# A block-quantised feed-forward layer: rounding by adding and subtracting a scaled number, with input and product groups interleaved on VectorE

### What is the reference?

```python
_GRID = jnp.array([0.0, 0.5, 1.0, 1.5, 2.0, 3.0, 4.0, 6.0], dtype=jnp.float32)
_MID = jnp.array([0.25, 0.75, 1.25, 1.75, 2.5, 3.5, 5.0], dtype=jnp.float32)
def fp4_quant_dequant(x):
    shape = x.shape
    xb = x.reshape(shape[:-1] + (shape[-1] // BLOCK, BLOCK))
    scale = jnp.max(jnp.abs(xb), axis=-1, keepdims=True) / 6.0
    scale = jnp.maximum(scale, jnp.float32(1e-12))
    xn = xb / scale
    idx = jnp.searchsorted(_MID, jnp.abs(xn))
    q = _GRID[idx] * jnp.sign(xn) * scale
    return q.reshape(shape)
def fp4_linear(x, w):
    return jnp.einsum('bsk,nk->bsn', fp4_quant_dequant(x), fp4_quant_dequant(w))
gate = fp4_linear(x, w_gate)      # 128 -> 352
y = fp4_linear(x, w_up)           # 128 -> 352
h = jax.nn.silu(gate) * y
return fp4_linear(h, w_down)      # 352 -> 128
```

### Which lines change?

The comparisons with seven middles, and the Abs and Sign ahead of them, give way to one number per value, made by ScalarE: |y| times 2^22 - 2^12. VectorE adds the larger of it and a fixed number to y and subtracts it again, so that the rounding of the sum leaves y on the grid. The quantising has seven steps instead of thirteen or fourteen, all on VectorE save that number. Tokens are quantised in four groups instead of at once: the first inside the normalisation, and group r+1 in round r, its steps alternating with those of the hidden values of group r-1, and the products of group r placed between them. The hidden values get two buffers; the copy of a group's turned tokens goes, the matrix products read the turned tokens directly; ScalarE makes all copies out of PSUM of tokens and hidden values. The weights use the same seven steps, one in each round of the cross attention.

```diff
-Q_V = ["amax", "scale", "rscale", "ay", "a7", "a6", "a5", "b4", "b3", "b2", "b1", "q", "signed", "out"]
-Q_A = ["abs", "sign"]
+QUANT = ["amax", "scale", "rscale", "y", "sum", "round", "out"]
...
+BELOW = 1.0 - 2.0 ** -22
+NEAR = 1.25
+FAR = 2.0 ** 22 - 2.0 ** 12
...
+def quant_vector(c, q, step, src, dst):
...
+    if step == "amax":
+        return nc.vector.tensor_reduce(q.scale[:, :], blocks(src), AX.X, ALU.max, apply_absolute_value=True)
+    if step == "scale":
+        return nc.vector.tensor_scalar(q.scale[:, :], q.scale[:, :], 1.0 / 6.0, 1e-12, ALU.mult, ALU.max)
+    if step == "rscale":
+        return nc.vector.reciprocal(q.rscale[:, :], q.scale[:, :])
+    if step == "y":
+        return nc.vector.scalar_tensor_tensor(out=blocks(q.y[:, :]), in0=blocks(src), scalar=BELOW, in1=wide(q.rscale),
+                                              op0=ALU.mult, op1=ALU.mult)
+    if step == "sum":
+        return nc.vector.scalar_tensor_tensor(out=q.y[:, :], in0=q.far[:, :], scalar=NEAR * FAR, in1=q.y[:, :], op0=ALU.max, op1=ALU.add)
+    if step == "round":
+        return nc.vector.scalar_tensor_tensor(out=q.y[:, :], in0=q.far[:, :], scalar=NEAR * FAR, in1=q.y[:, :], op0=ALU.max,
+                                              op1=ALU.subtract)
+    return nc.vector.scalar_tensor_tensor(out=blocks(dst), in0=blocks(q.y[:, :]), scalar=-1.0, in1=wide(q.scale), op0=ALU.mult, op1=ALU.mult)
...
+def quant_scalar(c, q):
+    return c.nc.scalar.activation(q.far[:, :], q.y[:, :], ACT.Abs, scale=FAR)
...
-        hh, hq = s.sb("hh", [P, 4, I]), s.sb("hq", [P, 4, I])
+        hh, hq = s.sb("hh", [P, 2, 4, I]), s.sb("hq", [P, 4, I])
...
         @block.tensor
...
+            turn_tokens(0)
+            products(0, 0)
+            products(0, 1)
+            for r in range(G + 1):
+                if r < G:
+                    products(r, 2)
+                    products(r, 3)
+                if r < G - 1:
+                    turn_tokens(r + 1)
+                if r >= 1:
+                    turn_hidden(r - 1)
+                if r < G - 1:
+                    products(r + 1, 0)
+                    products(r + 1, 1)
+                if r >= 1:
+                    result(r - 1)
...
         @block.vector
...
+            ln_vector(c, dve, V, A, PE, None, n1, between={"xn0": first_tokens})
+            for r in range(G + 2):
+                quantising, ahead_, hidden_ = 1 <= r <= G, r < G - 1, r < G
+                for step, after in (("amax", ()), ("scale", ()), ("rscale", ()), ("y", (0, 1)), ("sum", (2,)), ("round", (3,))):
+                    if quantising:
+                        hidden(step, r - 1)
+                    if ahead_:
+                        tokens(step, r + 1)
+                    if step == "y" and r >= 2:
+                        dve.wait_ge(*PE.at(f"out_{r - 2}"))
+                        xs = c.x[:, 4 * (r - 2):4 * (r - 2) + 4, :].rearrange("p i d -> p (i d)")
+                        nc.vector.tensor_tensor(xs, ps[:, 7, :], xs, ALU.add).then_inc(V.did(f"x_{r - 2}"), 1)
+                    for j in after if hidden_ else ():
+                        product(r, j)
+                if ahead_:
+                    tokens("out", r + 1)
+                if quantising:
+                    hidden("out", r - 1)
...
         @block.scalar
...
+            for r in range(G + 1):
+                if r >= 1:
+                    act.wait_ge(*V.at(f"hy_{r - 1}"))
+                    quant_scalar(c, qh).then_inc(A.did(f"hfar_{r - 1}"), 1)
+                if r < G - 1:
+                    far_tokens(r + 1)
+                if r < G:
+                    silu(r, 2)
+                    silu(r, 3)
+                if r < G - 1:
+                    copy_tokens(r + 1)
+                if r >= 1:
+                    for k in range(IC):
+                        act.wait_ge(*PE.at(f"hT{k}_{r - 1}"))
...
+                        nc.scalar.copy(hT[0:wide_[k], k, :], ps[0:wide_[k], 4 + k, :]).then_inc(A.did(f"hT{k}_{r - 1}"), 1)
+                if r < G - 1:
+                    silu(r + 1, 0)
+                    silu(r + 1, 1)
```

More of the change, by code:

```diff
@@ L157, with ln_vector @@
 LN_P = ["ln_PT0", "ln_PT1", "ln_PT2", "ln_PT3"]
-def ln_vector(c, dve, V, A, PE, tp, n=None):
+def ln_vector(c, dve, V, A, PE, tp, n=None, between=None):
     nc, n = c.nc, n or Norm(c)
-    g = n.tag
+    g, between = n.tag, between or {}
     def measured(i):
@@ L187, in normalised @@
         last.then_inc(V.did(f"{g}_xn{i}"), 1)
+        if f"xn{i}" in between:
+            between[f"xn{i}"]()
     measured(0)
@@ L2685, in __init__ @@
         self.scale, self.rscale = s.sb(f"{tag}_scale", [P, n]), s.sb(f"{tag}_rscale", [P, n])
-        self.ay, self.sign = (s.sb(f"{tag}_{k}", [P, n * BLK]) for k in ("ay", "sign"))
-        self.a, self.b = s.sb(f"{tag}_a", [P, n * BLK]), s.sb(f"{tag}_b", [P, n * BLK])
-def quant_vector(c, dve, q, V, A, tag, t, src, dst):
+        self.y, self.far = s.sb(f"{tag}_y", [P, n * BLK]), s.sb(f"{tag}_far", [P, n * BLK])
+BELOW = 1.0 - 2.0 ** -22
+NEAR = 1.25
+FAR = 2.0 ** 22 - 2.0 ** 12
+def quant_vector(c, q, step, src, dst):
     nc = c.nc
@@ L2746, in quantised_ffn @@
     wide_ = [P, P, rest]
+    G = NT // 4
     with Stage(c, name) as s:
@@ L2762, in quantised_ffn @@
[L2762 to L2765, removed]
-        n1 = Norm(c, turned=False)
-        flat = lambda m: m[:, :, :].rearrange("p i k -> p (i k)")
@@ L2768, in quantised_ffn, with v_round @@
-        block = s.block()
[L2770 to L2775, removed]
+        n1 = Norm(c, turned=False)
+        cut = n1.V.index("ln_xn0") + 1
+        def v_round(r):
+            H, X, h = 1 <= r <= G, r < G - 1, r < G
+            return ([f"hamax_{r - 1}"] * H + [f"xamax_{r + 1}"] * X + [f"hscale_{r - 1}"] * H + [f"xscale_{r + 1}"] * X +
+                    [f"hrscale_{r - 1}"] * H + [f"xrscale_{r + 1}"] * X + [f"hy_{r - 1}"] * H + [f"xy_{r + 1}"] * X +
+                    [f"x_{r - 2}"] * (r >= 2) + [f"h0_{r}", f"h1_{r}"] * h +
+                    [f"hsum_{r - 1}"] * H + [f"xsum_{r + 1}"] * X + [f"h2_{r}"] * h + [f"hround_{r - 1}"] * H + [f"xround_{r + 1}"] * X +
+                    [f"h3_{r}"] * h + [f"xout_{r + 1}"] * X + [f"hout_{r - 1}"] * H)
@@ new lines, in quantised_ffn @@
+        V = Steps(s.sem("vector_steps"), (1, ["wgT", "wdT"] + n1.V[0:cut] + [f"x{n}_0" for n in QUANT] + n1.V[cut:] +
+                                          [n for r in range(G + 2) for n in v_round(r)]))
+        A = Steps(s.sem("scalar_steps"), (1, ["wuT"] + n1.A[0:n1.A.index("ln_xn0") + 1] + ["xfar_0"] + n1.A[n1.A.index("ln_xn0") + 1:] +
+                                          ["xT_0", "silu0_0", "silu1_0"] +
+                                          [n for r in range(G + 1) for n in [f"hfar_{r - 1}"] * (r >= 1) + [f"xfar_{r + 1}"] * (r < G - 1) +
+                                           [f"silu2_{r}", f"silu3_{r}"] * (r < G) + [f"xT_{r + 1}"] * (r < G - 1) +
+                                           [f"hT{k}_{r - 1}" for k in range(IC)] * (r >= 1) + [f"silu0_{r + 1}", f"silu1_{r + 1}"] * (r < G - 1)]))
@@ new lines, in quantised_ffn @@
+        PE = Steps(s.sem("tensor_steps"), (1, ["wgT", "wuT", "wdT", "xT_0", "gu0_0", "gu1_0"] +
+                                           [n for r in range(G + 1) for n in [f"gu2_{r}", f"gu3_{r}"] * (r < G) + [f"xT_{r + 1}"] * (r < G - 1) +
+                                            [f"hT{k}_{r - 1}" for k in range(IC)] * (r >= 1) + [f"gu0_{r + 1}", f"gu1_{r + 1}"] * (r < G - 1) +
+                                            [f"out_{r - 1}"] * (r >= 1)]))
+        flat = lambda m: m.rearrange("p i k -> p (i k)")
@@ L2786, in _, with turn_tokens @@
             last.then_inc(PE.did("wdT"), 1)
[L2787 to L2790, removed]
+            def turn_tokens(g):
+                if g >= 3:
+                    pe.wait_ge(*V.at(f"x_{g - 3}"))
+                pe.wait_ge(*V.at(f"xout_{g}"))
                 for j in range(4):
-                    last = nc.tensor.transpose(ps[:, 6 + i % 2, P * j:P * j + P], xq[:, 4 * i + j, :], c.ident[:, :])
-                last.then_inc(PE.did(f"xT{i}"), 1)
@@ L2795, in body @@
[L2795 to L2813, removed]
-                    for k in range(IC):
[L2815 to L2828, removed]
@@ L2830, in _, with products @@
-            rounds(pe, body)
+                    last = nc.tensor.transpose(ps[:, 7, P * j:P * j + P], xq[:, 4 * g + j, :], c.ident[:, :])
+                last.then_inc(PE.did(f"xT_{g}"), 1)
+            def products(g, j):
+                if j >= 2:
+                    pe.wait_ge(*V.at(f"h{j - 2}_{g}"))
+                else:
+                    pe.wait_ge(*A.at(f"xT_{g}"))
+                    if g > 0:
+                        pe.wait_ge(*V.at(f"h{j + 2}_{g - 1}"))
+                    else:
+                        pe.wait_ge(*V.at("wdT"))
+                for m in (0, 1):
```

(153 more changed lines are left out.)

32 lines of the change are left out of this document (1 added, 31 removed).

### What does the profiler show before the change?

How to read it: one execution, slowest core, us unless ns; L and a number is a source line. 1 busy time by engine, 2 the same in 40 slices (tenths; PEclk the granted TensorE clock), 3 DMA queues, 4 the chain that set the end, 5 groups by cost and what they waited for, 6 DMA issues and landing times. The chain is left out here.

```text
span 2855.8 us, 74657 instructions
## 1 busy us (share of the span) xinstructions
PE 2523.7 (88%) x31148; PEld 1704.0 (60%) x31148; DVE 1949.7 (68%) x6311; ACT 1417.2 (50%) x2641; POOL 432.9 (15%) x304
## 2 busy tenths in 40 slices
PE   7997844898999999999999999999969998998543
PEld 5776743555777466666666666666545555675323
DVE  5554423675211588888888888888578885696776
ACT  3442313665333355555555555555479953444421
POOL 1000022540000100000000000000008930664100
PEclk9998977998999899999999999999689999999766
DMA  7980141000000100000100000010012211980000
GB/s 234 330 291 11 53 120 37 10 3 18 15 23 8 55 26 26 26 26 26 37 26 25 26 26 26 26 37 3 10 34 96 96 31 54 345 280 9 2 0 15
DMA packets 73377, 181.16 MB, mean 63 GB/s; under 512 B 12130, under 2 KB 39718, under 8 KB 73009
## 3 DMA queue, kind: packets, MB, share of 16 engines
q1 hardware_dynamic: 72016, 174.52, 18.8%
q0 software_dynamic: 1024, 1.85, 0.2%
HBM read 145.80 MB, written 30.79 MB: 62 GB/s over the span
## 5 line engine op out<-in xcount | busy, mean ns | idle before, releaser
L3284 DVE CUSTOM_DVE_ANT_0 L_xattn_junk<-L_xattn_ps_mx,L_xattn_shift 128x512 f32<-128x512 f32 (+1 forms) x1024 | 544.9, 569 | 140.2 <-issue 138.9
L3355 ACT ACTIVATE L_xattn_pT<-L_xattn_ps_st 128x512 f32<-128x512 f32 x768 | 417.0, 595 | 352.7 <-PE L_xattn_ps_st L3112 231.2
L3127 PE MATMUL L_xattn_ps_mx<-L_xattn_kT,L_xattn_qb 32*128 32x512 f32 (+1 forms) x2048 | 514.2, 554 | 1.2 <-DVE L_xattn_tops L3284 1.2
L3112 PE MATMUL L_xattn_ps_st<-L_xattn_qb,L_xattn_kT 32*128 32x256 f32 (+1 forms) x3328 | 471.7, 383 | 0.0
L3322 DVE TENSOR_TENSOR L_xattn_pT<-L_xattn_pT,L_xattn_capT 128x1024 f32<-128x1024 f32 (+1 forms) x325 | 362.3, 1115 | 18.3 <-ACT L_xattn_pT L3355 15.9
L3112 PEld LDWEIGHTS L_xattn_ps_st<-L_xattn_qb,L_xattn_kT 32*128 32x128 f32 (+1 forms) x3328 | 341.0, 185 | 7.0
L3177 PE MATMUL L_xattn_ps_pv<-L_xattn_pT,L_xattn_v 128*17 128x128 f32 x6656 | 266.9, 279 | 0.0
L3177 PEld LDWEIGHTS L_xattn_ps_pv<-L_xattn_pT,L_xattn_v 128*17 128x17 f32 x6656 | 150.8, 98 | 144.4 <-issue 114.4
L3127 PEld LDWEIGHTS L_xattn_ps_mx<-L_xattn_kT,L_xattn_qb 32*128 32x128 f32 x2048 | 169.4, 185 | 32.0 <-DVE L_xattn_tops L3284 27.2
L3139 PE MATMUL L_xattn_ps_st<-L_xattn_less,L_xattn_ones_b 3*128 3x512 bf16 x768 | 187.6, 390 | 0.4 <-ACT L_xattn_pT L3355 0.4
L3050 POOL TENSOR_TENSOR L_xattn_qb<-ln_sq,L_xattn_four 128x256 f32<-128x256 f32 x32 | 20.5, 642 | 995.3 <-PE L_xattn_ps_st L3112 989.4
(11 more groups left out here) (639 smaller groups left out, 4968.7 us busy)
## 6 DMA issues: line engine op xcount, KB each, us to landing
L_xattn_ctx<-in_ctx SPq DMA_DIRECT2D x64, 768.0 KB
context_turned<-L_xattn_ctxT SPq DMA_DIRECT2D x32, 800.5 KB, 9.5
L_xattn_ctxT<-context_turned SPq DMA_DIRECT2D x32, 800.5 KB, 4.6
L_xattn_rest<-context_turned SPq DMA_DIRECT2D x32, 544.5 KB, 8.9
L_attn_cc<-scratch_rows SPq DMA_DIRECT2D x32, 512.0 KB, 3.7
L_xattn_out_keys<-scratch_q SPq DMA_DIRECT2D x32, 200.1 KB, 9.9
L_ffn_w<-in_L_ffn_w SPq DMA_DIRECT2D x4, 1024.0 KB, 10.5
L_ffn_w<-in_L_ffn_W SPq DMA_DIRECT2D x16, 256.0 KB, 3.1
```

The costliest lines, as they stand in the source:

```text
L3112: last = nc.tensor.matmul(st[0:chunk[j], w % 3, 256 * c2:256 * c2 + 256], kT[n % 3][r:r + 32, P * j:P * j + chunk[j]], qb[n % 3][r:r + 32, ...
L3127: last = nc.tensor.matmul(mx[:, w % 3, to:to + width], qb[n % 3][32 * g:32 * g + 32, 2 * (p % 2):2 * (p % 2) + 2, :].rearrange("p h q -> p ...
L3284: last = nc.vector.tensor_tensor_reduce(out=junk[:, w % 3, to:to + width], in0=mx[:, w % 3, to:to + width], in1=shift[:, k0:k0 + width], s ...
L3355: nc.scalar.activation(pT[b % HELD][:, :, gi, :], st[:, w % 3, :].rearrange("p (c k) -> p c k", c=2), ACT.Exp)\
```

### How long did it take before?

| | |
|---|---|
| median of 3 runs (lowest, highest) | 2854.14 us (2849.26, 2856.76) |
| profiled execution: time, span | 2857.67 us, 2855.8 us |
| busy over the span: PE, DVE, ACT | 88%, 68%, 50% |
| the layer, from its first transposes to the end | 2682.6 to 2855.8 us |
| quantising all tokens | 2693.8 to 2720.7 us |
| one round (Abs of one group to Abs of the next) | 2734.07 to 2762.71 us |
| in it: Abs and Sign on ScalarE | 2.65 us |
| in it: the quantising steps after them | 2736.73 to 2753.35 us |
| in it: the transposes, on the chain of waits | 2.82 us |
| in it: products and output product after them | 2756.22 to 2762.7 us |
| the last output product | 2843.89 to 2849.24 us |

### What was predicted before the run?

It took VectorE's quantising steps, with nothing running beside them, as the last layer's path: 20 us start, rounds of 17, 19, 17 and 14, a 10 us tail and the store, about 105 us, 67 less; 2787 us, between 2770 and 2804.

### Faster or slower?

Change in run time: -2.4%.

The changed kernel takes 2781.93 us (median of 4 runs, 2778.15 to 2786.3) where the kernel before takes 2855.4 us: a ratio of 0.9757, 95% interval 0.9737 to 0.9777, 73.5 us less. The profiled execution took 2781.68 us with a span of 2779.9 us; that of before had 2855.8 us. The last layer, from its first transposes to the end, fell from 173.2 us (2682.6 to 2855.8) to 98.9 us (2681.0 to 2779.9), which is 74.3 of the 75.9 us between the two spans. What lies ahead of it differs by 1.6 us.

The account below looks back on a forecast made before the run.

Parts of the forecast that it names:

- Hidden steps, 19 to 9 us of VectorE a group: Hidden-value quantising: five full-width steps plus reciprocal and scale, 9.0 us against about 19 us, 10 us less in each of four rounds.
- 52 us less VectorE work: Last layer: hidden steps 10 us less in each of four rounds and tokens 12 us less, together 52 us.
- the tokens: Token quantising in the last layer: from 26 us to four groups of about 3.5 us, 12 us less.
- Rounds of 17, 19, 17 and 14 us: Last layer's four rounds, stalls included; a middle round has 15.3 us of VectorE work, where a round took 28.6 us.
- A stall of 2 to 5 us a round: Residual ahead of the products in VectorE's queue waits for TensorE's transposes, gate/up and output products; adds 2 to 5 us.
- The chain on TensorE: Transposes, two gate/up products and the output product, ahead of the residual: about 8 us at the full clock.
- TensorE at its low level: Rival, chance 0.02 for slower: in-order queues and low clock lock waits together, rounds exceed 28.6 us, about 2866 us.
- 20 us to the start of round 1: Last layer's stretch ahead of its first round: about 20 us, given without separate terms.
- The weights save little: Weight steps moved ahead of the last layer save little, as TensorE was busy 40.00 of 40 us there.
- about 105 us: Whole quantised last layer: about 105 us, 67 us less than its 173 us.
- the tail: End of the last layer, behind the four rounds and ahead of the store: 10 us.
- my own expectation for the new order with the old arithmetic, 35 us: Stated for a follow-up run: VectorE paces the rounds, layer about 137 us where it took 173, near 2820 us.

### Why was the prediction right, and which terms were mis-sized?

The main cause: fewer quantising steps on VectorE, which had been on the path with almost nothing beside them. With the new arithmetic alone, in the old order, the last layer went from 171.0 to 124.8 us, 46.2 of the 74.3 us it lost in all. The remaining 28 us come with the new order: VectorE works on tokens and products while TensorE and ScalarE do what it used to wait for. How much of the 28 us is this overlap, how much the copies that moved from VectorE to ScalarE and how much TensorE's higher clock was not separated.

A round, below, is the stretch in which VectorE quantises the hidden values of one of the four groups of 512 tokens.

- **Hidden steps, 19 to 9 us of VectorE a group: right.** In the changed kernel they were 36.0 us for four groups, 9.0 us each. With the new arithmetic alone a group took 10.7 us from its maximum to its output, 1.39 us of it on ScalarE; Abs, Sign and the steps behind them took 19.3 us before.
- **52 us less VectorE work: too small.** It was 60 us (128.1 to 67.8 us busy in the layer). The sum counted steps only. It left out 6.9 us of copies out of PSUM that moved to ScalarE, and that the records of neighbours of different groups overlap. In the other direction, the tokens took 3.9 us a group, where 3.5 us were forecast.
- **Rounds of 17, 19, 17 and 14 us: each 1.5 to 3.1 us too long.** They took 15.0, 17.2, 15.5 and 10.9 us. In a full round VectorE was busy for 14.2 us instead of 15.3 us, because a step of 1.62 us is followed 1.54 us later by one that does not need its result.
- **A stall of 2 to 5 us a round where VectorE adds the layer's output to x (the residual): in the range in two rounds, below it in one, and its cause only in part right.** The chain on TensorE ahead of it took 8.3 us in round 2, where about 8 us were forecast, and VectorE waited 2.9, 4.0 and 1.0 us there in rounds 2, 3 and 4. The forecast had the wait come from the place of this sum in VectorE's queue, ahead of the products. With the sum moved behind the round's last product the 7.9 us were gone there, but VectorE's waits for SiLU and for ScalarE's number rose from 1.4 to 6.1 us, and the layer lost only 1.5 us: by one trace of each kernel, most of the wait lies in the order of TensorE's work, where the last two products of a round stand behind the same output product. The forecast also feared TensorE at its low level. Its mean granted clock was 0.64 to 0.70 in three of the old rounds, where it stood still for the 17 us of steps; in the new rounds 2 to 4 it was 0.89, and its longest pause in round 2 was 3.6 us. The clock that the forecast took from the old rounds was no longer the clock of the new ones.
- **20 us to the start of round 1: too short.** It took 25.3 us from the first transposes. Of these 2.8 us are weight transposes and copies, 13.6 us the normalisation with the first group's steps inside it, and 8.9 us a stretch at a mean clock of 0.80 in which the first group's products took 6.7 us. The forecast gave no terms for its 20 us, so which of them it had too small stays open.
- **The weights save little: right.** With the thirteen old steps put back for the weights alone, the kernel took 2782.55 us against 2781.93 us; TensorE was busy for 112 of 115 us in that stretch with either.

That the total came within about 6 us is in part luck, as errors of both signs met: about 105 us were forecast for the layer and 98.9 us measured. The rounds were 8.4 us shorter than forecast and the start 5.3 us longer; the tail took 9.2 us where 10 us were forecast, and the store 5.8 us. The 2781.93 us lie within 2770 to 2804 us.

The forecast did not separate the two halves, and my own expectation for the new order with the old arithmetic, 35 us, failed. It gained 11.4 us in the layer by itself: Abs stood behind SiLUs that wait for TensorE in ScalarE's queue, and VectorE waited 21 us for it. With Abs moved ahead the layer gained 23.0 us. The new arithmetic asks ScalarE for its number only after four of VectorE's own steps, and waited 0.8 us for it over all hidden groups, in the same place of the queue.

### What carries over to other kernels?

Count the full-width passes of the engine that works while the others wait: taking them away pays nearly their whole length, here 46 us, before any reordering. When another engine's result opens a sequence, look at what stands ahead of it in that engine's queue; an algorithm that needs it later is worth more than one that needs it first. A gain in one part of a long program is read in that part by itself: two ratios to the kernel before that were level (0.9955 and 0.9943) hid 11.6 us between them, and a median 14 us lower stood beside a gain of 1.5 us in the layer.

### What did the runs show of the hardware?

**Neighbours on VectorE overlap if the second does not need the first.** Round 2 of the changed kernel, in order of time (start us, us, engine, line, op):

```profile
2731.09 1.62 DVE L2710 SCALAR_TENSOR_TENSOR L_ffn_qh_y<-L_ffn_qh_far,L_ffn_qh_y 128x1408 f32<-128x1408 f32 x1
2732.63 0.68 DVE L2710 SCALAR_TENSOR_TENSOR L_ffn_qx_y<-L_ffn_qx_far,L_ffn_qx_y 128x512 f32<-128x512 f32 x1
2733.23 0.51 DVE L2881 TENSOR_TENSOR L_ffn_hh<-L_ffn_gate,L_ffn_ps_all 128x352 f32<-128x352 f32 x1
2733.66 1.62 DVE L2712 SCALAR_TENSOR_TENSOR L_ffn_qh_y<-L_ffn_qh_far,L_ffn_qh_y 128x1408 f32<-128x1408 f32 x1
```

and round 4, where each step waits for the one before it, on the chain of waits:

```profile
2759.96 1.62 DVE L_ffn_qh_y L2710
2761.61 1.64 DVE L_ffn_qh_y L2712
...
2763.27 1.64 DVE L_ffn_hq L2714
```

A step of 1.62 us is followed after 1.54 us in the first and after 1.65 us in the second: 0.11 us a step for the dependence and its wait. The Trainium skill's page "VectorE: DVE Perf Modes", section "Two Vector instructions with no wait between them", says that a held instruction starts only when every earlier Vector instruction has finished. The independent steps here were not held in that sense: they began 0.08 us before the record ahead of them ended. No run here shows a held one.

**A step on two SBUF operands took nearly three times as long beside GpSimd.** Two of the weights' steps of the changed kernel, and after them GpSimd's work around them:

```profile
2481.20 4.00 DVE L2707 SCALAR_TENSOR_TENSOR L_ffn_ahead_qw_y<-L_ffn_ahead_w,L_ffn_ahead_qw_rscale 128x1120 f32<-128x1120 f32 x1
2492.59 1.44 DVE L2710 SCALAR_TENSOR_TENSOR L_ffn_ahead_qw_y<-L_ffn_ahead_qw_far,L_ffn_ahead_qw_y 128x1120 f32<-128x1120 f32 x1 [2.79 <-ACT L_ffn_ahead_qw_far L2718]
```

```profile
2480.00 4.88 POOL L3732 TENSOR_SCALAR L_xattn_out_keys<-L_xattn_mask 128x1536 bf16<-128x1536 uint8 x1 [3.16 <-DVE L_xattn_mx L3873]
...
2488.78 4.94 POOL L3732 TENSOR_SCALAR L_xattn_out_keys<-L_xattn_mask 128x1536 bf16<-128x1536 uint8 x1 [3.33 <-DMA L_xattn_rest<-context_turned]
```

The step that began 1.2 us into GpSimd's instruction took 4.00 us, and the one that began 3.8 us into the next took 1.44 us. The Trainium skill's page "SBUF — State Buffer", section "SBUF: two separate sides", describes a pair of ports that VectorE and GpSimd hold exclusively for a whole instruction, the other being blocked. Taken by the records, this does not fit as it stands: the first step ended 0.3 us after GpSimd's record, too soon for one that takes 1.4 us and had been blocked to that record's end, and the second went on while GpSimd's record still ran for 1.1 us. Both fit if the ports come free about 1 us before the record ends, and spans on GpSimd are rough. That stretch took the same time with more such steps in it (the thirteen old ones), and no run took GpSimd's work away to show the cause alone.

**The same earlier layers end at different moments.** In the traces of the whole program the last layer's copy of the down weights began between 2670.07 and 2687.01 us, though the eleven layers ahead of it are the same but for the weights' steps. TensorE's clock differs between them where the many-head cross attention ends, from 2020 to 2060 us: in the four traces in which the copy began at 2683.20 us or later its mean granted clock was 0.50 to 0.66 there, and in the three in which it began at 2679.58 us or earlier 0.80 to 0.91. In the 20 us ahead of that TensorE was busy for 20.00 us at a clock of 1.00 in all seven. The first product of the next layer started at 2083.5 us in the changed kernel and at 2072.8 us in the one with the residual moved, which is 10.7 of their 13.1 us. Most of these 13.1 us thus arise in an earlier layer that the edit leaves alone. Why an execution gets the one clock or the other is not shown.
